# A two-layer graph network on eight cores: the hand-written order of the whole program redrawn, with larger loads, 64-row turns and a second buffer for the turned probabilities

## The chip, the cores and the metric

One Trainium2 chip, all 8 cores. Each core works on its own 4 of the 32 sequences and runs the same program; nothing is exchanged between cores. The metric is the device time of the slowest core in microseconds (us).

## What is computed

The reference, cut to what matters (B = 32 sequences of 256 tokens with 256 features, 8 heads of 32; `adj` is a 256 x 256 matrix of zeros and ones):

```python
def layer0(h, adj):                    # masked attention
    q, k, v = split(h @ Wq.T + bq), split(h @ Wk.T + bk), split(h @ Wv.T + bv)
    scores = einsum('bhqd,bhkd->bhqk', q, k) / sqrt(32)
    attn = softmax(where(adj == 0, -inf, scores), axis=-1)
    return merge(einsum('bhqk,bhkd->bhqd', attn, v)) @ Wo.T + bo

def layer1(h, adj):                    # sum over neighbours
    mi, mj = h @ W[:, :256].T, h @ W[:, 256:].T
    deg = adj.sum(axis=1)
    return deg[None, :, None] * (mi + b) + einsum('ij,bjo->bio', adj, mj)

h = maximum(layernorm(x), 0); x = x + layer0(h, adj)
h = maximum(layernorm(x), 0); x = x + layer1(h, adj)
```

## The kernel before

Everything is written by hand, engine by engine: each engine has one list of steps that it works through in order, and a step waits for counters (semaphores) that other engines raise. So the order of the lists is the schedule, and a step that waits holds back all that stands behind it on its engine. `n` is the sequence (0 to 3), `t` a tile of 128 tokens (two of them), `c` a chunk of 128 features, `h` a head, `u` a pair of heads.

For each sequence:

- VectorE takes the mean and variance (`gather_1`, `moments_1`), GpSimd raises the variance to the power -1/2 (`scale_1`), and VectorE or GpSimd normalises (`norm_1`).
- TensorE turns (transposes) the result with an identity matrix (`turn_input`, 4 matmuls with 128 x 128). ScalarE writes the rounded high part with the ReLU (`input_hi`), VectorE the rest (`input_lo`): every product with weights is made of three passes, high x high, high x low and low x high. The weights are split alike (`weight_hi`, `weight_lo`).
- TensorE projects (`project_q`, `project_k`, `project_v`, 12 matmuls with 256 columns each), ScalarE copies Q and K out of the accumulator banks with their biases, VectorE V.
- `scores` (for 4 heads; 8 matmuls in the list, 16 rows in the trace, since an f32 matmul leaves two). VectorE adds the mask and takes the minimum of the negated row (`row_minima`, L524), ScalarE takes the exponentials and their sums (`exps`, L320), TensorE turns them (`turn_probs`, 16 matmuls on 64 rows, two row groups side by side in two banks), ScalarE copies them to `PT` (`copy_probs`, L329), TensorE weighs V with them (`weigh`). The reciprocal sums are spread, turned (`turn_denominators`) and multiplied in (`normalise`).
- `project_out`, then the second layer in the same manner: `add_input`, `gather_2`, `moments_2`, `scale_2`, `norm_2`, `turn_hidden`, `hidden_hi`/`hidden_lo`, `neighbours` and `own` (12 matmuls each), `neighbours_hi`/`neighbours_lo`, `aggregate` (8 matmuls with the adjacency), `add_own`, `add_aggregate`, and the store by SyncE.

The four sequences are interleaved in the lists. There are 8 banks of 512 columns; `bank=` gives the bank of a step and `freed=` the counters after which it may be overwritten. Sequence 3 is worked in two halves of 128 tokens from `normalise` to the store, and so is the first turn of sequence 0. Loads are issued by SyncE in one list (L173 to L188): two halves of X[0], the identity, the weights k and q, the biases, X[1], the adjacency, the weight v, the three bias rows broadcast to all 128 partitions, X[2], the weights o, j, i, the turned adjacency, X[3]. Every row of a load is 1 KB long in memory. `PT` is one buffer, so `copy_probs` of a sequence waits until `weigh` of the one before has read it. `keep_busy` issues matmuls on zeros that nothing reads (L727). In ScalarE's list of before, `weight_hi('v')` (L356) stands ahead of `copy_k(0, 0)`, and in VectorE's `weight_lo('v')` (L611) ahead of `norm_1(1)`.

## Time and profile before

| what | us |
|---|---|
| median of 3 runs (lowest, highest) | 99.22 (98.12, 99.23) |
| span of the profiled execution, slowest core (core 3) | 100.0 |
| spans of its eight cores, 0 to 7 | 93.9, 96.4, 95.9, 100.0, 95.7, 93.7, 95.5, 98.5 |
| busy on core 3: PE, ACT, DVE, POOL | 86.1, 68.7, 63.6, 35.0 |
| chain that ended last: PE, DVE, DMA | 57%, 17%, 12% |

The span runs from the first to the last instruction of a core; the profiled execution has no time of its own shown beside its span. PE is TensorE, ACT ScalarE, DVE VectorE, POOL GpSimd, SP SyncE. The three runs lie 0.8 to 1.9 us below the profiled span.

### The profile page before, as it was taken

How to read it: one execution, taken by the hardware profiler on the slowest of the kernel's cores; microseconds unless marked ns; L12 is line 12 of the kernel's file. 1: busy time of each engine (PE TensorE's matmuls, PEld its weight loads, DVE VectorE, ACT ScalarE, POOL GpSimd, SP SyncE). 2: the span in 40 equal slices, each digit the busy share in tenths (PEclk: the TensorE clock that was granted, in tenths of full speed). 3: DMA queues.
4: the chain of work that ended last, by engine and by line, in shares of the span. 5: the costliest groups of instructions: out<-in, count | busy, mean ns of one | idle time of the engine just before them, and what ended most of it. 6: DMA issues, size and time to landing. Idle time of an engine off the chain costs nothing.

```text
span 100.0 us, 2563 instructions; the slowest of 8 cores (93.7 to 100.0 us)
## 1 busy us (share of the span) xinstructions
PE 86.1 (86%) x918; PEld 72.5 (72%) x918; DVE 63.6 (64%) x231; ACT 68.7 (69%) x191; POOL 35.0 (35%) x45
## 2 busy tenths in 40 slices
PE   5928494299999799998999999997899999999990
PEld 5908393259988697586988758896658984998880
DVE  0240712989627820959349995499679676879571
ACT  5025004564999999959999999999959997511410
POOL 1069310798999800004051200505115080055000
PEclk9995559555999999999999999999999999999999
DMA  2679897000000000000000000000300000030303
GB/s 68 158 168 240 197 297 273 34 9 7 0 3 3 0 0 0 7 0 7 0 0 0 0 0 7 0 3 0 104 7 10 0 0 0 7 105 3 105 0 105
DMA packets 4828, 4.81 MB, mean 48 GB/s; under 512 B 464, under 2 KB 4688, under 8 KB 4816
## 3 DMA queue, kind: packets, MB, share of 16 engines
q1 hardware_dynamic: 4816, 4.66, 16.4%
q8 instruction: 7, 0.11, 0.6%
q14 instruction: 5, 0.04, 0.1%
HBM read 3.61 MB, written 1.05 MB: 47 GB/s over the span
## 4 chain that ended last, share of the span: by engine, by line
PE 57%; DVE 17%; DMA 12%; issue 6%; SPq 3%; ACT 2%; DVEq 0%; ACTq 0%
PE banks L741 20%; DMA raw_v<-in_weights 12%; PE banks L733 11%; PE banks L788 9%; PE banks L814 6%; PE banks L749 5%; DVE PR L524 5%; PE banks L803 5%; SPq L168 3%; DVE XN L480 3%; PE banks L859 2%; ACT MJ L350 1%; DVE GT L498 1%; DVE raw_i L590 1%; DVE RDX L539 1%
## 5 line engine op out<-in xcount | busy, mean ns | idle before, releaser
L320 ACT ACTIVATE PR<-PR,MN 128x256 f32<-128x256 f32 x64 | 31.8, 508 | 1.5 <-DVE MN L524 1.4
L524 DVE CUSTOM_DVE_ANT_0 PR<-banks,mask 128x256 f32<-128x256 f32 x64 | 23.2, 417 | 7.0 <-PE banks L788 6.8
L329 ACT ACTIVATE PT<-banks 128x1024 f32<-128x1024 f32 x16 | 16.0, 1017 | 0.1
L320 ACT ACTIVATION_READ_ACCUMULATOR PR<-PR,MN 128x1 f32 x64 | 12.7, 199 | 0.0
L244 POOL TENSOR_TENSOR OT<-OF,OT 128x512 fp32r<-128x512 f32 x3 | 3.9, 1284 | 22.1 <-ACT OT L339 22.1
L749 PE MATMUL banks<-idn,XN 128*128 128x128 f32 x32 | 6.1, 310 | 5.8 <-DVE XN L480 5.3
L803 PEld LDWEIGHTS banks<-idn,PR 64*128 64x128 f32 x256 | 9.0, 139 | 2.4 <-issue 1.2
L803 PE MATMUL banks<-idn,PR 64*128 64x64 f32 x256 | 10.7, 227 | 0.0
L250 POOL TENSOR_TENSOR X<-X,deg_bias 128x512 f32<-128x512 f32 x4 | 5.1, 1280 | 15.6 <-DVE X L560 15.6
L733 PE MATMUL banks<-HT,split_k 128*128 128x256 f32 x48 | 8.7, 338 | 2.2 <-DVE HT L498 2.2
L788 PE MATMUL banks<-K,Q 32*128 32x256 f32 x128 | 10.1, 433 | 0.0
L733 PEld LDWEIGHTS banks<-HT,split_k 128*128 128x128 f32 x48 | 7.7, 238 | 3.3 <-issue 1.7
L469 DVE BATCH_NORM_STATS2 bn<-X 128x6 f32<-128x256 f32 x16 | 6.1, 415 | 5.7 <-DMA X<-in_x 5.6
L749 PEld LDWEIGHTS banks<-idn,XN 128*128 128x128 f32 x32 | 3.8, 154 | 7.6 <-issue 7.5
L727 PE MATMUL banks<-zeros 128*128 128x128 f32 x38 | 7.8, 368 | 1.0 <-DVE zeros L599 1.0
L814 PE MATMUL banks<-PT,V 128*32 128x256 f32 x128 | 8.1, 384 | 0.0
L727 PEld LDWEIGHTS banks<-zeros 128*128 128x128 f32 x38 | 7.1, 278 | 1.1 <-DVE zeros L599 1.0
L480 DVE TENSOR_SCALAR XN<-X,mv,rs 128x256 f32<-128x256 f32 x12 | 5.5, 487 | 3.6 <-POOL rs L210 3.6
L788 PEld LDWEIGHTS banks<-K,Q 32*128 32x128 f32 x128 | 6.3, 201 | 1.8 <-issue 1.1
L733 PE MATMUL banks<-HT,split_q 128*128 128x256 f32 x48 | 7.3, 306 | 0.0
L210 POOL TENSOR_TENSOR rs<-ve,minus_half 128x2 f32<-128x2 f32 (+1 forms) x10 | 6.9, 686 | 0.8
L240 POOL TENSOR_TENSOR X<-X,rows 128x512 f32<-128x512 f32 x4 | 5.3, 1334 | 5.2 <-DMA rows<-in_bias_rows 4.5
(65 smaller groups left out, 149.9 us busy)
## 6 DMA issues: line engine op xcount, KB each, us to landing
X<-in_x SPq DMA_DIRECT2D x3, 256.0 KB, 8.8
rows<-in_bias_rows SPq DMA_DIRECT2D x1, 384.0 KB, 12.1
X<-in_x SPq DMA_DIRECT2D x2, 128.0 KB, 2.9
raw_k<-in_weights SPq DMA_DIRECT2D x1, 256.0 KB, 4.8
raw_q<-in_weights SPq DMA_DIRECT2D x1, 256.0 KB, 5.6
adj_i<-in_adjacency SPq DMA_DIRECT2D x1, 256.0 KB, 8.1
raw_v<-in_weights SPq DMA_DIRECT2D x1, 256.0 KB, 11.7
raw_o<-in_weights SPq DMA_DIRECT2D x1, 256.0 KB, 12.5
```

The costliest lines, as they stand in the source:

```text
L210: pool.tensor_tensor(rs[:, span(t)], ve[:, span(t)], minus_half[:, span(t)], ALU.pow).then_inc(ok, 1)
L320: done = act.activation(PR[n][:, h, t], PR[n][:, h, t], ACT.Exp, scale=-1.0, bias=MN[n][:, h, t:t + 1], accum_out=DEN[n][:, h, t:t + 1])
L329: act.activation(PT[:, u], banks[:, bank:bank + 2], ACT.Copy).then_inc(pt_ok, 1)
L480: done = dve.tensor_scalar(dst[:, i], src[:, i], mv[:, i, 0:1], rs[:, i:i + 1], ALU.subtract, ALU.mult)
L524: done = dve.tensor_tensor_reduce(out=PR[n][:, h, t], in0=by_tile(bank, None)[:, t], in1=mask[:, t], scale=-SCALE, scalar=3e38, op0=ALU.ad ...
L727: pe.matmul(banks[:, bank, :P], zeros[:], zeros[:], start=True, stop=True)
L733: done = pe.matmul(dst[:, N * i:N * i + N], w[:, u, k, P * k_out:P * k_out + P], src[:, v, k], start=(m == 0), stop=(m == len(products) - 1))
L741: done = pe.matmul(by_tile(bank, t)[:, i], src[:, u, k, tokens(tile)], w[:, v, k], start=(m == 0), stop=(m == len(products) - 1))
L749: done = pe.transpose(in_chunks(bank, t)[:, c, P * i:P * i + P], src[:, tile, P * c:P * c + P], idn[:])
L788: done = pe.matmul(by_tile(banks_of_heads[a], None)[:, t], Q[n][rows_a, c, tokens(t)], K[n][rows_a, c], start=True, stop=True)
L803: done = pe.transpose(banks[:, bank + g, at_col:at_col + P // 2], PR[n][rows_g, h, t, tokens(k)], idn[rows_g, rows_g])
L814: done = pe.matmul(in_chunks(bank, None)[HD * a:HD * a + HD, c].rearrange("p (t g i) -> p t g i", t=TT, g=2), V[n][:, k, HD * h:HD * h + H ...
```

## The change

The computation is the same. What is done otherwise:

- All five lists, the banks and the engine of many copies are drawn anew. On VectorE instead of ScalarE: `weight_hi` of k and i; the copies of K for sequences 1, 2, 3 and of Q for 1 and 3; `copy_probs` (0,3), (1,3), (2,0); `copy_denominators` 1 and 2; `attended_hi` 0, 2 and 3. On GpSimd instead of VectorE: `norm_2(0)` and `weight_lo('v')`; on VectorE instead of GpSimd: `weight_lo('q')`. `copy_probs` (2,1) to (3,3) and the other exponentials stay on ScalarE.
- The weights, the adjacency, X and the output are laid out on the host so that each partition's 512 numbers are contiguous: a load has 128 rows of 2 KB.
- The identity is not loaded: GpSimd writes it (`affine_select`). The bias rows are loaded into one partition (3 KB) and spread by TensorE with a column of ones (`spread_rows`, two steps), and ScalarE copies them (`copy_rows`). The biases and the bias rows are issued by ScalarE, not SyncE.
- Five turns (of the input 2, the hidden 1, the denominators 1, 2, 3) are made as `turn_probs` is: 8 matmuls on 64 rows into two banks, next to a `turn_probs`.
- `PT` has two buffers.
- Sequence 3 is worked whole to its end, its store still in two parts, but both after the same counter.
- `keep_busy` has 13 matmuls and stands only ahead of the first projections (before: 19, of which 14 stood there and 5 later).
- The `+ eps` of the halves of sequence 0 is made by VectorE.

```diff
+        ones = sb("ones", [1, P])
-        PT = sb("PT", [P, PAIRS, 2, 2 * N])
+        PT = two("PT", [P, PAIRS, 2, 2 * N])
-                load(raw[w][:], weights[D * i:D * i + D].rearrange("(c p) o -> p c o", p=P), weight_loaded[w])
+                load(raw[w][:], weights[i], weight_loaded[w])
-            load(idn[:], ident, ident_loaded)
             load_weight(1, "k")
             load_weight(0, "q")
-            load(bias_cols[:], biases, bias_loaded)
-            load(rows[:], bias_rows.rearrange("(a s f) -> a s f", a=1, s=3).to_broadcast([P, 3, D]), rows_loaded)
...
+            pool.affine_select(idn[:], zeros[:], pattern=[[-1, P]], base=0, channel_multiplier=1,
+                               compare_op=ALU.not_equal, fill=1.0).then_inc(ident_set, 1)
...
+            act.dma_start(bias_cols[:], biases).then_inc(bias_loaded, N_DMA)
+            act.dma_start(row_line[:], bias_rows.rearrange("(a s f) -> a s f", a=1, s=3)).then_inc(rows_loaded, N_DMA)
...
+            def copy_probs(n, u, bank, others=False):
+                dve.wait_ge(t_mm, PAIRS * n + u + 1)
+                if others:
+                    await_other_engine(dve, pt_ok, PAIRS * n + u)
+                if n >= 2:
+
+                    dve.wait_ge(o_mm, FC * (n - 2) + u // 2 + 1)
+                dve.tensor_copy(PT[n][:, u], both(bank)).then_inc(pt_ok, 1)
...
+                        else:
+                            at_col = HALF * (len(tiles(t)) * c + i)
+                            for g in range(2):
+                                rows_g = slice(HALF * g, HALF * g + HALF)
+                                done = pe.transpose(banks[:, bank[g], at_col:at_col + HALF], src[rows_g, tile, P * c:P * c + P],
+                                                    idn[rows_g, rows_g])
...
+            def spread_rows(part, bank, freed=()):
+                pe.wait_ge(rows_loaded, N_DMA)
+                pe.wait_ge(ones_set, 1)
+                await_readers(freed)
+                if part == 0:
+                    pe.matmul(by_tile(bank, None), ones[:], row_line[:, :2], start=True, stop=True).then_inc(spread_mm, 1)
...
-            turn_input(2, bank=7, freed=((v_ok, 1),))
+            turn_input(2, bank=(2, 3), freed=((min_ok, 7), (k_ok, 3),))
```

ScalarE's list from its start to the first exponentials (`PR<-PR,MN`), before:

```order
L285 ACTIVATE split_k<-raw_k 128x512
L285 ACTIVATE split_q<-raw_q 128x512
L294 ACTIVATE HT<-banks 128x2x128 x2
L285 ACTIVATE split_v<-raw_v 128x512
L302 ACTIVATE K<-banks,bias_cols 128x256
L302 ACTIVATE Q<-banks,bias_cols 128x256 x2
L285 ACTIVATE split_o<-raw_o 128x512
L302 ACTIVATE K<-banks,bias_cols 128x256
L294 ACTIVATE HT<-banks 128x512
L285 ACTIVATE split_i<-raw_i 128x512
L285 ACTIVATE split_j<-raw_j 128x512
L320 ACTIVATE PR,DEN<-PR,MN 128x256 x2
```

The same stretch of the changed program:

```order
L353 ACTIVATE HT<-banks 128x2x128 x2
L344 ACTIVATE split_q<-raw_q 128x512
L363 ACTIVATE K<-banks,bias_cols 128x256
L363 ACTIVATE Q<-banks,bias_cols 128x256
L363 ACTIVATE K<-banks,bias_cols 128x256
L344 ACTIVATE split_v<-raw_v 128x512
L422 ACTIVATE rows<-banks 128x512
L344 ACTIVATE split_o<-raw_o 128x512
L344 ACTIVATE split_j<-raw_j 128x512
L353 ACTIVATE HT<-banks 128x512
L363 ACTIVATE Q<-banks,bias_cols 128x256
L381 ACTIVATE PR,DEN<-PR,MN 128x256 x14
```

The split of v has gone behind the copies of K and Q of sequence 0, the splits of k and i have gone to VectorE, and the splits of o and j still stand ahead of the first exponentials.

VectorE's list from the normalised sequence 0 (`XN<-X,mv_0,rs_0`) on, before:

```order
L480 TENSOR_SCALAR XN<-X,mv_0,rs_0 128x256 x2
L469 BN_STATS bn_1<-X 128x6 x2
L498 SCALAR_TENSOR_TENSOR HT<-banks,HT 128x2x128 x2
L475 BN_AGGR mv_1<-bn_1 128x2 x2
L458 TENSOR_REDUCE deg<-adj_i 128x2
L445 TENSOR_TENSOR split_v<-raw_v,split_v 128x512
L480 TENSOR_SCALAR XN<-X,mv_1,rs_1 128x256 x2
L469 BN_STATS bn_2<-X 128x6 x2
```

The same stretch of the changed program:

```order
L549 TENSOR_SCALAR XN<-X,mv_0,rs_0 128x256 x2
L510 CAST split_k<-raw_k 128x512
L573 SCALAR_TENSOR_TENSOR HT<-banks,HT 128x2x128 x2
L505 TENSOR_TENSOR split_q<-raw_q,split_q 128x512
L533 BN_STATS bn_1<-X 128x6 x2
L539 BN_AGGR mv_1<-bn_1 128x2 x2
L522 TENSOR_REDUCE deg<-adj_i 128x2
L518 TENSOR_SCALAR mask<-adj_i 128x512
L549 TENSOR_SCALAR XN<-X,mv_1,rs_1 128x256 x2
L533 BN_STATS bn_2<-X 128x6 x2
```

The low part of HT of sequence 0 no longer stands behind the statistics of X[1], and nothing of the weight v is left in this list.

TensorE's list of the changed program from the turn of the input 2 on (`idn,XN 128x64 x8` is the new form of a turn, `idn,PR` a `turn_probs`):

```order
L881 MATMUL banks<-idn,XN 128x64 x8
L936 MATMUL banks<-idn,PR 128x64 x16
L921 MATMUL banks<-K,Q 128x256 x8
L936 MATMUL banks<-idn,PR 128x64 x32
L859 MATMUL banks<-HT,split_k 128x256 x12
L921 MATMUL banks<-K,Q 128x256 x8
L936 MATMUL banks<-idn,PR 128x64 x16
L859 MATMUL banks<-HT,split_q 128x256 x12
```

Before, from the first `turn_probs` on:

```order
L803 MATMUL banks<-idn,PR 128x64 x16
L749 MATMUL banks<-idn,XN 128x128 x4
L788 MATMUL banks<-K,Q 128x256 x8
L741 MATMUL banks<-split_v,HT 128x256 x12
L803 MATMUL banks<-idn,PR 128x64 x16
L733 MATMUL banks<-HT,split_k 128x256 x12
L803 MATMUL banks<-idn,PR 128x64 x16
L733 MATMUL banks<-HT,split_q 128x256 x12
```

The turn of the input 2 has become eight small matmuls ahead of the first `turn_probs`, the projection of v for sequence 1 has moved ahead of it, and two `turn_probs` follow each other.

## Rows read from the trace of the kernel before

**Rows 1.** Spans and mean granted TensorE clock of the cores.
```profile
core 0: 93.9 us, clock 1.000
...
core 3: 100.0 us, clock 0.931
```

**Rows 2.** Timeline of core 3: start, length, instruction, idle before it.
```profile
16.27 0.63 ACT L285 ACTIVATE split_v<-raw_v 128x512 fp32r<-128x512 f32 x1 [6.88 <-DMA raw_v<-in_weights]
16.81 0.46 ACT L302 ACTIVATE K<-banks,bias_cols 128x256 f32<-128x256 f32 x1
16.93 0.69 DVE L445 TENSOR_TENSOR split_v<-raw_v,split_v 128x512 fp32r<-128x512 f32 x1 [4.08 <-ACT split_v L285]
20.39 2.09 PE L788 MATMUL banks<-K,Q 32*128 32x256 f32 x16
20.49 0.60 ACT L294 ACTIVATE HT<-banks 128x512 fp32r<-128x512 f32 x1 [0.86 <-PE banks L749]
23.50 0.51 ACT L320 ACTIVATE PR<-PR,MN 128x256 f32<-128x256 f32 x1 [1.38 <-DVE MN L524]
```

**Rows 3.** The same of core 0.
```profile
10.29 0.63 ACT L285 ACTIVATE split_v<-raw_v 128x512 fp32r<-128x512 f32 x1 [1.17 <-DMA raw_v<-in_weights]
10.74 1.62 PE L733 MATMUL banks<-HT,split_k 128*128 128x256 f32 x6 [1.59 <-DVE HT L498]
15.64 1.15 PE L788 MATMUL banks<-K,Q 32*128 32x256 f32 x16
18.59 0.51 ACT L320 ACTIVATE PR<-PR,MN 128x256 f32<-128x256 f32 x1 [1.06 <-DVE MN L524]
```

**Rows 4.** DMA queues of core 3; issues: name, count, KB each, median us to landing.
```profile
DMA packets 4828, 4.81 MB, mean 48 GB/s; under 512 B 464, under 2 KB 4688, under 8 KB 4816
...
raw_j<-in_weights SPq DMA_DIRECT2D x1, 256.0 KB, 10.6
```

**Rows 5.** Timeline of core 3: SP issues its first load and raw_j.
```profile
0.73 0.86 SPq L168 DMA_DIRECT2D X<-in_x  x2
...
8.71 1.80 SPq L168 DMA_DIRECT2D raw_j<-in_weights  x1
```

**Rows 6.** Stretches of core 0: us, busy (x instructions) of PE, PEld, DVE, ACT, POOL, clock, DMA, GB/s.
```profile
18.60:93.90 75.30, 69.48 (x834) 57.78 (x832) 53.25 (x202) 60.88 (x177) 23.99 (x27) 1.00 0.05 16
91.20:93.90 2.70, 0.00 (x0) 0.00 (x0) 0.48 (x2) 0.00 (x0) 0.00 (x0) 1.00 0.29 97
```

**Rows 7.** PE's timeline on core 0 from its middle to its end.
```profile
29.41 1.70 PE L733 MATMUL banks<-HT,split_q 128*128 128x256 f32 x12
31.04 0.71 PE L803 MATMUL banks<-idn,PR 64*128 64x64 f32 x16
31.68 0.66 PE L749 MATMUL banks<-idn,RDX 128*128 128x128 f32 x4
32.27 1.15 PE L788 MATMUL banks<-K,Q 32*128 32x256 f32 x16
61.45 0.60 PE L727 MATMUL banks<-zeros 128*128 128x128 f32 x4
...
86.56 0.39 PE L727 MATMUL banks<-zeros 128*128 128x128 f32 x2
```

**Rows 8.** Waits of PE on core 0, 18 to 94: us in total, times, longest.
```profile
PE banks L749 <- DVE RDX L539: 0.9, 1, 0.9
...
PE banks L749 <- DVE XN L480: 0.2, 1, 0.2
```

**Rows 9.** Groups of core 3 by form: xcount, busy us, mean ns, idle before.
```profile
L329 ACT ACTIVATE PT<-banks 128x1024 f32<-128x1024 f32 x16 | 16.0, 1017 | 0.1
L512 DVE TENSOR_TENSOR V<-banks,rows 128x512 f32<-128x512 f32 x4 | 2.8, 688 | 1.7 <-PE banks L741 1.7
L450 DVE CAST adjT_r<-adjT_i 128x512 fp32r<-128x512 int32 x1 | 0.4, 422 | 0.0
L597 DVE TENSOR_TENSOR raw_j<-banks,raw_j 128x256 f32<-128x256 f32 x2 | 0.8, 424 | 0.1
```

More of the change, by code:

```diff
@@ L715, in _ @@
+            add_aggregate(2, bank=0)
+            add_aggregate(3, bank=7)
         @block.tensor
@@ L903, in _ @@
-            turn_denominators(1, bank=1, freed=((pt_ok, 8),))
-            weigh(1, 0, bank=2)
-            weigh(1, 1, bank=2)
-            turn_probs(2, 0, bank=5, freed=((min_ok, 22), (min_ok, 23),))
-            neighbours(0, bank=1, freed=((r_ok, 2),))
-            turn_probs(2, 1, bank=3, freed=((min_ok, 21),))
-            own(0, bank=2, freed=((of_ok, 2),))
-            scores(3, 0, (0, 5, 6, 7), freed=((pt_ok, 9), (v_ok, 4), (min_ok, 24),))
-            aggregate(0, bank=1)
-            project_out(1, bank=2, freed=((mib_ok, 1),))
@@ L922, in _ @@
-            turn_probs(3, 1, bank=4, freed=((of_ok, 3), (min_ok, 29),))
-            keep_busy(1, bank=6, freed=((min_ok, 30),))
-            own(1, bank=7)
-            project_out(2, bank=6)
-            neighbours(1, bank=7, freed=((mib_ok, 2),))
-            turn_probs(3, 2, bank=2, freed=((pt_ok, 13),))
-            turn_probs(3, 3, bank=0)
-            turn_denominators(3, bank=4, freed=((pt_ok, 14),))
-            weigh(3, 0, bank=5)
-            weigh(3, 1, bank=5)
-            aggregate(1, bank=7)
@@ new lines, in _ @@
+            turn_probs(1, 1, bank=(4, 5), freed=((r_ok, 1),))
+            project_k(3, bank=3, freed=((min_ok, 18),))
+            scores(2, 1, (6, 1, 2, 7), freed=((of_ok, 1), (pt_ok, 5), (min_ok, 19),))
+            spread_rows(1, bank=0, freed=((min_ok, 20),))
+            project_out(0, bank=3, freed=((k_ok, 5),))
+            project_q(3, bank=1, freed=((min_ok, 22),))
+            project_v(2, bank=2, freed=((min_ok, 23),))
+            turn_probs(1, 2, bank=(4, 5), freed=((pt_ok, 6),))
@@ new lines, in _ @@
+            project_v(3, bank=5, freed=((min_ok, 25),))
+            turn_hidden(0, bank=0, freed=((min_ok, 26),))
+            project_out(1, bank=1, freed=((min_ok, 27),))
+            scores(3, 1, (3, 4, 2, 6), freed=((pt_ok, 12), (min_ok, 28),))
+            weigh(2, 0, bank=7)
+            weigh(2, 1, bank=7)
+            turn_probs(3, 0, bank=(0, 1), freed=((gt_ok, 1), (x1_ok, 2),))
+            turn_denominators(2, bank=(3, 4), freed=((min_ok, 30),))
+            neighbours(0, bank=2, freed=((min_ok, 31),))
@@ new lines, in _ @@
+            own(0, bank=3, freed=((r_ok, 3),))
+            turn_probs(3, 1, bank=(4, 5))
+            turn_probs(3, 2, bank=(6, 7), freed=((min_ok, 32), (of_ok, 3),))
+            project_out(2, bank=0, freed=((pt_ok, 13),))
+            turn_probs(3, 3, bank=(2, 3), freed=((mj_ok, 1), (mib_ok, 1),))
+            turn_hidden(1, bank=(6, 7), freed=((pt_ok, 15),))
+            turn_denominators(3, bank=(4, 5))
+            weigh(3, 0, bank=1)
+            weigh(3, 1, bank=1)
+            aggregate(0, bank=0, freed=((x1_ok, 3),))
@@ L951 @@
+            neighbours(1, bank=7)
+            project_out(3, bank=1)
+            turn_hidden(2, bank=0)
+            own(1, bank=7, freed=((mj_ok, 2),))
+            aggregate(1, bank=1, freed=((x1_ok, 4),))
+            own(2, bank=0)
+            turn_hidden(3, bank=7)
+            neighbours(2, bank=2)
+            neighbours(3, bank=7)
+            own(3, bank=1)
+            aggregate(2, bank=0, freed=((mib_ok, 3),))
+            aggregate(3, bank=7)
 def kernel(x, adj, L0_gnn_Wq, L0_gnn_bq, L0_gnn_Wk, L0_gnn_bk, L0_gnn_Wv, L0_gnn_bv, L0_gnn_Wo, L0_gnn_bo,
```

635 lines of the change are left out of this document (355 added, 280 removed).

## The prediction

> **What bounds the kernel now.** I read the spans of the cores first, since the time is that of the slowest. Core 0 has 93.9 and core 3 100.0 [rows 1], although all run one program: something outside the program decides 6 us. So I compared two cores. On core 3 the first exponentials start at 23.50, on core 0 at 18.59 [rows 2, 3]; from there to the end it is 100.0 - 23.5 = 76.5 on the one and 93.9 - 18.6 = 75.3 on the other. The difference is made almost wholly before the first exponentials; the 1.2 left goes with the lower of TensorE's two clocks, at which core 3 still runs shortly before (the first scores take 2.09 against 1.15 [rows 2, 3]). So time = start of the exponentials + 75.3.
>
> The start: on core 3 ScalarE waits 6.88 us for the weight v to land, up to 16.27, and the copy of K of sequence 0, which needs nothing of v, stands behind it and comes at 16.81. VectorE waits 4.08 for the same split before it may normalise sequence 1 [rows 2]. On core 0 v is there at 10.29 [rows 3].
>
> The rest: on core 0 PE is busy 69.48 of the 75.3 us after the first exponentials, ACT 60.88, DVE 53.25 [rows 6]. PE's own waits in it add up to 2.7 us (five of them, from 0.9 to 0.2) [rows 8], and it fills 1.6 us with matmuls on zeros (four places, first and last in rows 7). It ends at 91.2, and 2.7 us follow [rows 6], in which the last addition and the store are done. Useful PE work after the first exponentials is then 75.3 - 2.7 - 2.7 - 1.6 = 68.3 us. PE bounds this part, ACT follows closely, and DVE has 22 us to spare.
>
> **The start, changed.** ScalarE no longer waits for v before K, and no longer for k and q before the input. What stands last ahead of the exponentials is the split of j, then the high part of input 1 and the copy of Q. On core 3, j was issued at 8.71 and landed 10.6 later, at 19.3 [rows 4, 5]. The changed list carries 2309 KB up to and with j, where the old one carried 2754 (bias rows, 384 KB, and identity, 64 KB, are gone). At the same rate from the first issue at 0.7 [rows 5], j lands at 0.7 + 18.6 x 2309/2754 = 16.3. Behind it: split 0.63, high part 0.60, copy of Q 0.46 [rows 2], handovers 0.1: exponentials at 18.1 on the slow core, 5.4 earlier than 23.5. Bounds: 21.1 if j still lands at 19.3, and 17 if it lands early, for then the chain of core 0 decides. There the first projection starts at 10.74 [rows 3]; its input has been waiting for the weights k and q and for the statistics of X[1], which no longer stand ahead of it. I put it at 8.9, and scores at 13.5 instead of 15.64 [rows 3]. The lists then need until about 17, because ScalarE has seven short steps to do. The packets of 1 KB (4688 of 4828 are under 2 KB [rows 4]) become 2 KB; no row shows what that gives, so I take nothing for it and keep the lower bound.
>
> The Trainium skill, page "DMA: Bandwidth & Descriptors", section Specifications, asks for at least 512 B per transfer for full rate, so it expects nothing of 2 KB instead of 1 KB. By it j would land at 16.3 from the fewer bytes alone, or at 19.3 if the bytes are not what holds it up (rival 1); no run here has both sizes.
>
> The identity made by GpSimd is in no row. An average GpSimd instruction lasts 23.99/27 = 0.9 [rows 6]; from both sides it is 0.1 to some 4 us, and it has GpSimd to itself from 1.0 until the first power of the input, after 4 us, so nothing; past that it delays the first turn by the rest. The bias rows spread by TensorE lie in the wait for the copy of Q of chunk 0.
>
> **After the first exponentials, on PE.** Base 68.3. A turn of four blocks lasts from 31.68 to 32.27, 0.59; a turn of the probabilities does eight blocks in 31.68 - 31.04 = 0.64 [rows 7]. A 64-row turn of four blocks should take 0.32: five of them save 5 x 0.27 = 1.3. Its other end: no overlap outside a `turn_probs`, 16/8 of 0.59, that is +2.9 for five. I take -1.3, as each stands beside a `turn_probs`. The second `spread_rows` adds 0.5 (the four rows at 61.45 are two such f32 matmuls of 128 columns in 0.60 [rows 7]; this one has 256). Project_k(1) is now behind the first exponentials (+1.6, rows 7: 29.41 to 31.04) and project_v(0) ahead of them (-1.6). Work: 67.5.
>
> Waits and fill: 4.3 before. The five late `keep_busy` matmuls stood in waits, so taking them out alone gives nothing. What the new lists make of the waits no row shows. From below 1 us (a list without holes), from above 10 (VectorE, next part). By the nearest rows, the same lists' 4.3, I keep 4.3.
>
> ACT loses 3 copies of probabilities of 1.02 [rows 9], five of K or Q (two of 0.46 each), two of denominators and three of OT (0.6 as the high part, [rows 2]), 10.7 us in all, so it has 50 of 75 us. It stops being a neighbour of the bound. DVE takes them over: a 512-wide copy from a bank is 0.69, a 256-wide one 0.42, so 1024 wide is near 1.23 (bounds 1.0, which ScalarE needs, and 2.5, twice that); 3 x 1.23 + 7 x 0.69 + 4 x 0.42 (from SBUF, [rows 9]) = 10.2. Three row minima fall before the first exponentials, one pair of norms goes to GpSimd, halves are joined: -3. DVE comes to about 60.5 of 75. The double PT removes waits of ScalarE for `weigh`; ScalarE now has slack, so nothing.
>
> The end: the halves end in a last addition of 0.42 and a store of half the output that could start before; whole, the addition is 0.69 against twice 0.42 [rows 9] and both stores are issued behind it, 0.43 more. 2.7 becomes 3.4. The chain of sequence 3 behind project_out (addition 0.69, two statistics and two norms at 0.42 [rows 9], two GpSimd steps at 0.9 [rows 6]: 4.2 us) is covered by turn_hidden(2), own(1), aggregate(1) and own(2): 0.6 + 1.6 + 1.1 + 1.6 = 4.9 us of PE by rows 7. If that cover were short, each missing us would be paid once.
>
> **Sum.** 18.1 + 67.5 + 4.3 + 3.4 = 93.3 us of span on the slowest core, against 100.0. The median of the runs lies 0.8 below the profiled span, so **92.5 us**. The fast cores gain less, some 93.9 to 92.
>
> **The rivals.**
> 1. *The loads come no sooner.* The transfers on the slow cores are held up by other cores' traffic, and j lands at 19.3 as before: exponentials at 21.1, and 21.1 + 75.2 = 96.3, less 0.8: 95.5. For it: v is there 6 us later on core 3 than on core 0 with the same bytes [rows 2, 3]. Against: 16% fewer bytes. The Trainium skill's page "DMA: Bandwidth & Descriptors", section Specifications, would agree with this one as far as the row length goes.
> 2. *No holes.* With ACT relieved, waits shrink to 1.3, and j lands early: 17 + 67.5 + 1.3 + 3.4 = 89.2, less 0.8: 88.4. For it: PE has its largest waits on DVE steps queued behind ACT's. Against: DVE gets 10 us more.
> 3. *VectorE becomes a second bound, no change.* If its 22 us of waits stay (each is for PE or ACT) and its work is 60.5, the part after the first exponentials takes 82.5, and the time is 18.1 + 82.5 - 0.8 = 99.8.
> 4. *Slower: VectorE's queue holds the row minima back.* Two copies of probabilities stand in a row ((1,3) and (2,0)) behind a copy of denominators, each waiting for the turn just issued; then the minima of sequence 3, behind which ScalarE and scores of the same banks wait. If each of the 13 moved copies adds 0.3 of handover to the chain on top of rival 3, that is +3.9: 103.7. It decides once VectorE's idle after the first exponentials exceeds 23.5 us (18.1 + 60.5 + 23.5 - 0.8 = 101.3).
> 5. *The lists do the same work at another place.* If input 1 waits for X[1] rather than v, the start gains 2 instead of 5.4: 96. I hold it within rival 1.
>
> **Chances.** Forecast (91 to 94.5) 0.50; rival 1 (with 5) 0.20; rival 2 0.18; rival 3 0.08; rival 4 0.04. A measurement of this kernel tells about 2% from no change, so faster is below 97.2, slower above 101.2: faster 0.88, same 0.08, slower 0.04. The range goes from 89.3 (three quarters of the way to rival 2) to 96.8 (rival 1 and what a low clock in the first 25 us would add, up to 2 us, as scores and projections of core 3 show).
>
> **What the changed profile would show.** The cores' spans within 2.5 us of each other; the first exponentials at 17 to 18.5 on all; ScalarE's last wait before them for j or for PE, none for v. PE's waits after it near 4 us, eight-matmul turns at 0.32, ACT near 57 busy, DVE near 73. 3.4 us from PE's last matmul to the end. Wrong would be: first exponentials beyond 20 on a core (rival 1), PE waiting on VectorE copies for more than 6 us (rivals 3 and 4), or five turns that take 0.6 each.

## The result, and the profile after

The changed kernel takes 88.78 us (median of 4 runs, 87.54 to 90.04), the kernel before beside it 99.0 us: a ratio of 0.891, 95% interval 0.879 to 0.903. It is faster, as forecast, but by more: 92.5 was predicted, and the measured median lies below the lower end of the range, 89.3. (Medians are over all runs, while ratios leave out executions in which part of the chip ran visibly behind the rest, so a median can lie higher than its ratio says, and for two of the kernels below, the one with q first and the one with 1 KB rows and the wait, too little was left for a ratio.)

The spans of the cores, to be read against [rows 1]:

```profile
core 0: 85.4 us, clock 1.000
...
core 5: 85.5 us, clock 0.999
core 6: 88.2 us, clock 0.981
core 7: 85.4 us, clock 1.000
```

Seven cores are within 0.5 us of each other (85.4 to 85.9), and one is 2.5 late; before, they were spread over 6.3. In the changed kernel a run's time is the span of its slowest core and 1.8 us more: this execution has 90.04 for a span of 88.2, the others 88.51 for 86.7, 89.06 for 87.2, 87.54 for 85.7. In the runs of the kernel before it is 2.1 to 2.2 us more.

The packets and core 6's first loads, against [rows 4]:

```profile
DMA packets 2751, 4.36 MB, mean 49 GB/s; under 512 B 433, under 2 KB 945, under 8 KB 2738
...
raw_k<-in_weights SPq DMA_DIRECT2D x1, 256.0 KB, 4.6
raw_q<-in_weights SPq DMA_DIRECT2D x1, 256.0 KB, 6.0
...
raw_v<-in_weights SPq DMA_DIRECT2D x1, 256.0 KB, 7.2
raw_o<-in_weights SPq DMA_DIRECT2D x1, 256.0 KB, 7.9
raw_j<-in_weights SPq DMA_DIRECT2D x1, 256.0 KB, 8.1
```

j takes 8.1 us from issue to landing where it took 10.6, and SyncE issues it at 4.95, not at 8.71 [rows 5]: so it lands at about 13.1, not 19.3, and more of that is the earlier issue than the faster transfer. ScalarE waits for neither v nor j on any core. PE on core 0 up to the first exponentials, against [rows 3]:

```profile
8.19 1.70 PE L859 MATMUL banks<-HT,split_k 128*128 128x256 f32 x12 [0.78 <-POOL split_k L289]
9.72 0.88 PE L859 MATMUL banks<-HT,split_q 128*128 128x256 f32 x6
10.53 1.12 PE L1001 MATMUL banks<-row_line,ones 1*128 1x512 f32 x2
11.23 1.28 PE L921 MATMUL banks<-K,Q 32*128 32x256 f32 x16
12.45 0.66 PE L876 MATMUL banks<-idn,XN 128*128 128x128 f32 x4
12.86 0.96 PE L859 MATMUL banks<-HT,split_q 128*128 128x256 f32 x6
```

And ScalarE's there (same columns), the last three of eight steps that it works through without a wait from 10.70 on, and the first exponentials:

```profile
12.95 0.64 ACT L344 ACTIVATE split_j<-raw_j 128x512 fp32r<-128x512 f32 x1
13.47 0.60 ACT L353 ACTIVATE HT<-banks 128x512 fp32r<-128x512 f32 x1
13.95 0.49 ACT L363 ACTIVATE Q<-banks,bias_cols 128x256 f32<-128x256 f32 x1
14.30 0.53 ACT L381 ACTIVATE PR<-PR,MN 128x256 f32<-128x256 f32 x1
```

The first projection starts 2.5 us earlier than before, and 12 of its matmuls take 1.70, where six took 1.62. The scores come at 11.23 (15.64), the first exponentials at 14.30 (18.59). From there on, on core 0, against [rows 6, 8]: the stretch up to PE's last matmul, and the rest; then all of PE's waits in it.

```profile
14.30:81.90 67.60, 65.98 (x850) 56.44 (x849) 61.45 (x210) 52.02 (x158) 30.66 (x32) 1.00 0.03 10
81.90:85.40 3.50, 0.00 (x0) 0.00 (x0) 0.69 (x1) 0.00 (x0) 0.00 (x0) 1.00 0.43 150
```

```profile
PE banks L867 <- DVE MN L641: 1.0, 1, 1.0
PE banks L936 <- DVE MN L641: 0.3, 1, 0.3
PE banks L881 <- POOL XN L272: 0.2, 1, 0.2
```

PE waits 1.5 us in three places instead of 2.7 in five, and has no late matmuls on zeros. Behind its last matmul stand 3.5 us. ScalarE has 52 of 71 us, VectorE 62.

Core 6, the late one: first ScalarE's split of q, then VectorE's norm of sequence 1 and GpSimd's split of v, then PE:

```profile
8.17 0.63 ACT L344 ACTIVATE split_q<-raw_q 128x512 fp32r<-128x512 f32 x1 [0.53 <-DMA raw_q<-in_weights]
```

```profile
12.10 1.71 DVE L549 TENSOR_SCALAR XN<-X,mv,rs 128x256 f32<-128x256 f32 x2 [0.61 <-POOL rs L247]
```

```profile
12.40 1.27 POOL L289 TENSOR_TENSOR split_v<-raw_v,split_v 128x512 fp32r<-128x512 f32 x1 [0.33 <-ACT split_v L344]
```

```profile
13.96 0.93 PE L876 MATMUL banks<-idn,XN 128*128 128x128 f32 x4 [1.18 <-DVE XN L549]
14.54 1.63 PE L859 MATMUL banks<-HT,split_q 128*128 128x256 f32 x6
15.97 2.29 PE L867 MATMUL banks<-split_v,HT 128*128 128x256 f32 x12
```

The stretch behind the gap, with its granted clock (last but two):

```profile
13.90:17.00 3.10, 3.04 (x15) 3.07 (x16) 3.10 (x14) 1.33 (x3) 3.10 (x3) 0.54 0.10 40
```

On the seven other cores the norm takes 0.73 or 0.74. Here its second half ends at 13.81, just behind the split, which ends at 13.67. PE idles 1.18 us for it, and its granted clock in the next 3.1 us is 0.54, so mostly the lower level, 1.2 GHz, instead of 2.4: six in 1.63 instead of 0.96, twelve in 2.29 instead of 1.57. Exponentials start at 16.64, 2.3 later than on core 0. Of this, 1.5 is there when the turn of input 1 starts (13.96, 12.45): the norm starts 0.85 later and is 1.0 longer, and core 0 had some slack. The other 0.8 passes between the turn and the exponentials, at the lower clock. The norm starts late because q does: its load takes 6.0 us here (5.1 on core 0), ScalarE waits 0.53 for it, and VectorE does q's low part ahead of the norm, while GpSimd's split of v does not depend on q and keeps its time. So this late core begins with a late load after all, of q and not of v or j.

In all that follows two numbers of each core are compared: when its first exponentials start, and what is behind them (its span less that start). Behind them it is 75.3 us before and 70.8 to 71.1 after, on the cores at full clock.

### The profile page after: what moved, and what is told of

Read it like the earlier page. It is cut to its first block, busy times and chain, and to the rows that moved or that the text cites. A ratio compares the mean times of both kernels' runs of the same rounds, so it can differ in the third digit from the quotient of the medians.

```text
span 88.2 us, 2568 instructions; the slowest of 8 cores (85.4 to 88.2 us)
## 1 busy us (share of the span) xinstructions
PE 79.0 (89%) x930; PEld 68.0 (77%) x930; DVE 72.0 (82%) x243; ACT 59.2 (67%) x170; POOL 37.2 (42%) x44
## 3 DMA queue, kind: packets, MB, share of 16 engines
HBM read 3.15 MB, written 1.05 MB: 48 GB/s over the span
## 4 chain that ended last, share of the span: by engine, by line
PE 77%; DVE 11%; DMA 3%; issue 3%; POOL 2%; DVEq 0%
PE banks L867 26%; PE banks L859 14%; PE banks L921 10%; PE banks L936 9%; PE banks L947 7%; PE banks L992 4%; PE banks L876 3%; DMA X<-in_x 3%; DVE PR L641 3%; DVE deg_bias L528 2%; DVE XN L549 2%; POOL split_k L289 1%; PE banks L881 1%; PE banks L1001 1%; DVE bn L533 1%
## 5 line engine op out<-in xcount | busy, mean ns | idle before, releaser
L392 ACT ACTIVATE PT<-banks 128x1024 f32<-128x1024 f32 x13 | 13.1, 1020 | 1.3 <-PE banks L936 1.2
L381 ACT ACTIVATION_READ_ACCUMULATOR PR<-PR,MN 128x1 f32 x64 | 12.4, 194 | 0.0
L936 PE MATMUL banks<-idn,PR 64*128 64x64 f32 x256 | 10.1, 226 | 0.3 <-DVE MN L641 0.3
L921 PE MATMUL banks<-K,Q 32*128 32x256 f32 x128 | 9.3, 399 | 0.3 <-DVE Q L591 0.2
L252 POOL TENSOR_SCALAR ve<-mv 128x2 f32<-128x2 f32 x7 | 1.9, 269 | 17.9 <-DVE mv L539 17.8
L302 POOL TENSOR_TENSOR OT<-OF,OT 128x512 fp32r<-128x512 f32 x3 | 3.9, 1291 | 10.1 <-DVE OT L620 9.6
L859 PE MATMUL banks<-HT,split_k 128*128 128x256 f32 x48 | 6.8, 290 | 0.8 <-POOL split_k L289 0.8
L867 PE MATMUL banks<-split_o,OT 128*128 128x256 f32 x48 | 6.5, 285 | 1.0 <-DVE MN L641 1.0
L867 PE MATMUL banks<-split_v,HT 128*128 128x256 f32 x48 | 7.1, 303 | 0.0
L867 PEld LDWEIGHTS banks<-split_o,OT 128*128 128x128 f32 x48 | 5.9, 188 | 1.6 <-issue 1.6
L859 PEld LDWEIGHTS banks<-HT,split_k 128*128 128x128 f32 x48 | 6.0, 188 | 1.5 <-POOL split_k L289 1.0
L867 PEld LDWEIGHTS banks<-split_v,HT 128*128 128x128 f32 x48 | 6.8, 213 | 0.1
L859 PEld LDWEIGHTS banks<-HT,split_q 128*128 128x128 f32 x48 | 6.7, 206 | 0.1
```

What stands on the lines that cost most here:

```text
L302: pool.tensor_tensor(OT[n][:, LO, :, tokens(t)], OF[n][:, :, tokens(t)], OT[n][:, HI, :, tokens(t)].bitcast(F32), ALU.subtract).then_inc(o ...
L381: done = act.activation(PR[n][:, h, t], PR[n][:, h, t], ACT.Exp, scale=-1.0, bias=MN[n][:, h, t:t + 1], accum_out=DEN[n][:, h, t:t + 1])
L392: act.activation(PT[n][:, u], both(bank), ACT.Copy).then_inc(pt_ok, 1)
L859: done = pe.matmul(dst[:, N * i:N * i + N], w[:, u, k, P * k_out:P * k_out + P], src[:, v, k], start=(m == 0), stop=(m == len(products) - 1))
L867: done = pe.matmul(by_tile(bank, t)[:, i], src[:, u, k, tokens(tile)], w[:, v, k], start=(m == 0), stop=(m == len(products) - 1))
L921: done = pe.matmul(by_tile(banks_of_heads[a], None)[:, t], Q[n][rows_a, c, tokens(t)], K[n][rows_a, c], start=True, stop=True)
```

## The experiments: what made the start early

**The lists of before with the new layout** (rows of 2 KB for weights, adjacency, X and output; nothing else):

```diff
-                load(raw[w][:], weights[D * i:D * i + D].rearrange("(c p) o -> p c o", p=P), weight_loaded[w])
+                load(raw[w][:], weights[i], weight_loaded[w])
```

> The kernel before with the new layout alone (2 KB rows). Row length matters: v lands on cores 3 and 7 at 13 instead of 16.3, time 96. Row length doesn't: v at 16 on the slow cores and 98.5 to 99.5 us.

98.8 us, ratio 0.997 (0.988 to 1.005). Packets under 2 KB fall from 4688 to 1104. v's split now starts between 10.5 and 12.4 on all cores (before: 10.3 to 16.3), and the first exponentials at 18.0 to 20.8 (before: 18.4 to 23.5); 75.2 us follow on the cores at full clock. The time stays. Nor can the earlier v be put down to the rows: the kernel before without its late matmuls on zeros (below) has rows of 1 KB, and in its profiled execution v's split starts between 10.7 and 13.6. The split at 16.3, from which I argued, belongs to one execution of the kernel before, whose slowest core has 100.0 us, while its median stands for about 97.

**The lists of before with only the steps for v moved back** (`weight_hi('v')` behind `input_hi(1)`, `weight_lo('v')` behind `input_lo(1)`):

> The kernel before with the splits of the weight v moved alone: ScalarE's high part behind the high part of input 1, VectorE's low part behind its low part. If what was lost on the slow cores is the steps queued behind v, the first exponentials on cores 3 and 7 move from 23 to about 20 (then the splits of o, i and j hold them, at 19.3) and the time goes to 96 to 97. If the late landing itself (o and j too) is what counts, it stays at 98.5 to 99.5.

100.5 us, ratio 1.008 (0.993 to 1.024). The first exponentials lie at 19.7 to 20.7 on all cores, the spans at 95.9 to 98.5, and 75.9 to 78.1 us follow, so more than before. The wait for v is gone from in front of K, and nothing is gained: o, i and j stand ahead of the exponentials still, and v's split has joined them. My reading of the kernel before rested on this wait; taken out by itself it is worth nothing.

**The lists of before with the start in the new order** (among others, splits of o, i, j behind the first exponentials, low parts of input 0 ahead of the statistics of X[1]):

```diff
+            exps(0, 0)
             weight_hi('o')
             weight_hi('i')
             weight_hi('j')
-            exps(0, 0)
```

> The kernel before with the start of its lists in another order, on the same engines and with the same loads: the high parts of input 0 ahead of the split of q, the low parts ahead of the statistics of X[1], the mask earlier, the splits of v, o, i, j and the statistics of X[2] and X[3] off the way to the first exponentials. Theory (the order of the lists at the start is what was worth most): first exponentials from 18.4 to 23.5 down to 14.5 to 16, and since the rest takes 75.3 us, spans of 90 to 92 and 93 us of time. Rival (the new layout, the broadcast or the banks are needed for it): first exponentials stay at 18 or later, over 97 us.

102.1 us, ratio 1.040 (1.032 to 1.048). The first exponentials come at 14.63 on core 3, four us earlier than on the earliest core before, and at 14.8 to 18.3 on the others. Behind them stand 79.7 us on core 3 instead of 75.3, and 81.1 to 83.3 on the others, whose mean clocks are 0.947 to 0.982. PE on core 3:

```profile
22.72 0.63 PE L749 MATMUL banks<-idn,XN 128*128 128x128 f32 x4 [2.87 <-POOL XN L227]
```

The norm of sequence 2 comes from GpSimd behind the additions of bias and the splits of o and i, which had been early enough when the start was late. **With it moved ahead of them** (`scale_1(2)` and `norm_1(2)` ahead of `add_out_bias(0)` on GpSimd, the statistics of X[2] ahead of the low part of input 1 on VectorE):

> The kernel before with the early start of b_start, but with the normalisation of input 2 kept early too (statistics of X[2] ahead of the first row minima on VectorE; its scale and norm ahead of the bias additions and the splits of o and i on GpSimd). Theory 1 (an early start counts once what feeds the next steps moves with it; b_start lost it to a wait of TensorE for the norm of input 2): first exponentials near 15 to 16 and 75 to 76 us behind them on a full-speed core, spans of 90 to 92 there. Theory 2 (the old lists can't use an early start, only redrawn ones can): 78 to 80 behind the first exponentials, spans of 94 or more.

97.7 us, ratio 0.983 (0.975 to 0.990). First exponentials at 15.9 to 18.5, spans 93.3 to 95.3, 76.7 to 78.0 behind the first exponentials. So the old lists can use only a part of an early start: in them, "time = start of the exponentials + 75.3" is not a law, the 75.3 grows by 1.4 to 4.4 on cores at full clock as the start comes forward.

**The changed kernel with the two old orders in its start** (high part of q ahead of the input's, statistics of X[1] ahead of the low parts of the input):

```diff
+            weight_hi('q')
             input_hi(0, 0, bank=0)
             input_hi(0, 1, bank=7)
-            weight_hi('q')
...
+            gather_1(1)
             input_lo(0, 0, bank=0)
             input_lo(0, 1, bank=7)
             weight_lo('q')
-            gather_1(1)
```

> The changed kernel with the two orders of the old start back: the split of q ahead of the high parts of input 0 on ScalarE, and the statistics of X[1] ahead of the low parts on VectorE. Theory (these two waits for loads are the step of the start that I sized too small): first exponentials 1.5 to 3 us later than 14.3 and as much on the time, 91. Rival (the start is held by TensorE's speed and ScalarE's list): within 0.5 us.

93.94 us (90.61 to 94.66). On core 0 PE idles, then runs slow (granted clock 0.61 from 9.18 to 12.70):

```profile
9.18 2.23 PE L859 MATMUL banks<-HT,split_k 128*128 128x256 f32 x12 [1.79 <-DVE HT L573]
11.21 1.48 PE L859 MATMUL banks<-HT,split_q 128*128 128x256 f32 x6
```

The projection starts 1.0 later (on other cores up to 2.0), and its 18 matmuls end 2.1 later, since they take 3.5 instead of 2.4. First exponentials at 16.7 to 17.8, spans 87.6 to 88.8, and behind the first exponentials the same 71 us. Core by core these two orders, within the first steps of ScalarE and VectorE, are worth 1.8 to 3.3 us, leaving out core 6, which was late already; on core 0 it is 2.4, about half of it TensorE's clock.

## The experiments: what the loads are worth

**The changed kernel with rows of 1 KB**, **with a broadcast load** (384 KB to all partitions behind v, read by nothing: a load added, nothing left out), and **with both**:

> The changed kernel with the old layout in memory: 256 rows of 1 KB per load instead of 128 of 2 KB; orders, banks and the missing broadcast stay. Theory 1 (row length makes the loads land sooner): the split of j moves from 13 us to 15 or later on the slow cores, first exponentials from 14.3 to 16 or later, time near 91. Theory 2 (the order of the lists and the fewer bytes did it): first exponentials stay within 0.5 of 14.3 to 15, time within 1% of 88.8.

> The changed kernel with one load more, the 384 KB broadcast of the bias rows to all partitions, behind the weight v as in the kernel before; it goes to a buffer that nothing reads. Theory 1 (the broadcast, 384 reads of the same 3 KB, held up the loads behind it): splits of o and j at 16 or later on cores 3 and 7, first exponentials at 17 to 18, time 91 to 92. Theory 2 (it only adds its bytes): j lands 1.2 us later, which is within ScalarE's slack or costs up to 1 us: 89 to 90.

> The changed kernel with both loads undone, rows of 1 KB and the broadcast of 384 KB that nothing reads. Alone they cost 0.043 and 0.033 in the ratio to the kernel before. Theory 1 (both act through the same lateness of X[1], q, o and j on the slowest core): together 93 to 95 us. Theory 2 (only chance of the low clock): 91 to 92 as each alone.

| | us | ratio | first exponentials | spans |
|---|---|---|---|---|
| after | 88.78 | 0.891 (0.879 to 0.903) | 14.3 to 16.6 | 85.4 to 88.2 |
| 1 KB rows | 92.25 | 0.934 (0.925 to 0.943) | 14.5 to 18.5 | 85.4 to 91.0 |
| broadcast | 91.58 | 0.924 (0.915 to 0.932) | 15.6 to 18.4 | 86.4 to 90.1 |
| both | 91.12 | 0.917 (0.908 to 0.926) | 15.7 to 18.4 | 86.4 to 89.2 |

Behind the first exponentials all four have 71 us on the cores at full clock. With the broadcast ScalarE waits on seven of eight cores for the load of o, which the changed kernel shows on one core with 0.21. On core 3:

```profile
13.84 0.63 ACT L348 ACTIVATE split_o<-raw_o 128x512 fp32r<-128x512 f32 x1 [0.79 <-DMA raw_o<-in_weights]
```

There j is split at 14.51, where the changed kernel has 13.08, and the exponentials are as much later. Whether its 384 KB or its form as a broadcast cost this was not tried. The same layout that gave the old lists nothing is worth over 4% to the new ones, and the two do not add. The Trainium skill, page "DMA: Bandwidth & Descriptors", section Specifications, asks for 512 B per transfer for full rate; by that figure 1 KB rows would have lost nothing, and the time shows otherwise on these lists. The best core is at 85.4 with either layout; the loss is on single cores. Core 5 with 1 KB rows:

```profile
12.88 2.67 DVE L551 TENSOR_SCALAR XN<-X,mv,rs 128x256 f32<-128x256 f32 x2 [0.61 <-POOL rs L249]
```

```profile
12.87 1.26 POOL L291 TENSOR_TENSOR split_v<-raw_v,split_v 128x512 fp32r<-128x512 f32 x1
14.09 1.31 POOL L298 TENSOR_TENSOR X<-X,rows 128x512 f32<-128x512 f32 x1
15.63 1.27 POOL L298 TENSOR_TENSOR X<-X,rows 128x512 f32<-128x512 f32 x1 [0.23 <-DVE XN L551]
```

The norm's two halves end behind one GpSimd step each, and PE idles 2.44 before the turn; then its clock is at the lower level for 5 us:

```profile
15.60:20.60 5.00, 4.90 (x26) 4.71 (x26) 4.09 (x21) 3.03 (x11) 3.56 (x5) 0.50 0.02 3
```

On VectorE the norm stands behind the low part of q, and q takes 6.8 us from issue to landing on this core where it took 4.6 on core 5 of the changed kernel; the split of v hangs on K's copy instead, so a late q pushes the norm into it (on core 3 it was a late X[1]). It is long (1.70 to 2.68) on five of the eight cores with 1 KB rows, on one with 2 KB rows, and on none with 1 KB rows and the broadcast, so one execution does not tell how often. The page "SBUF — State Buffer" of the Trainium skill, section "SBUF: two separate sides", calls the port pair that VectorE and GpSimd share an exclusive lock: whichever starts first has it for its whole instruction, and the other is blocked. It concerns, by the same section, VectorE's instructions in a 2-port mode or with two inputs in SBUF; its section "Who interferes with whom" has `tensor_scalar` among those that can enter such a mode. The trace agrees for the norm, a `tensor_scalar`: 0.73 alone, 1.71 with one GpSimd step beside it, 2.67 with two, each time ending 0.14 or 0.15 behind the step on whose end it hangs. The trace of before had this too (the norm of sequence 1 took 1.68 to 1.70 on six of its eight cores, on core 0 beside an addition of the bias), and I had not seen it.

TensorE's gap ahead of the turn does not decide its clock alone. On core 7 with 1 KB rows it is almost as long as on core 5, 2.25, and on core 3 it is 1.18 as on core 6 of the changed kernel. Both keep the granted clock at 1.00 behind it. Core 7:

```profile
14.50 0.63 PE L878 MATMUL banks<-idn,XN 128*128 128x128 f32 x4 [2.25 <-DVE XN L551]
14.88 0.96 PE L861 MATMUL banks<-HT,split_q 128*128 128x256 f32 x6
```

From the turn to the first exponentials it is 1.8 us on both, as on core 0 of the changed kernel, against 2.7 on its core 6 and 2.8 on core 5 here.

## The experiments: the wait for GpSimd's step

**GpSimd's split of v waits until VectorE has normalised input 1**, with 2 KB and with 1 KB rows:

```diff
             scale_1(1)
+            pool.wait_ge(xn1_ok, entered(1))
             weight_lo('v')
```

> The changed kernel with one more wait: GpSimd's split of v waits until VectorE has normalised input 1. Theory (the late cores come from GpSimd's split of v running beside VectorE's norm of input 1, which then takes 1.7 or 2.7 instead of 0.73, and from TensorE's lower clock after the gap): the norm takes 0.73 on all 8 cores, first exponentials within 14.0 to 15.1 on all, spans 85 to 86.3, time 87.3, ratio to before 0.88. Rival (it is one event like another, cores are late at random): some core still at 87 or more, ratio 0.89 as without it.

> The same wait, and rows of 1 KB instead of 2 KB. Theory A (rows of 1 KB cost by themselves, since q and v land later: q's split at 8.95 instead of 8.17): first exponentials 0.5 to 1 later than with 2 KB on the cores where q is late, spans 86 to 87, ratio 0.89. Theory B (almost all of the cost of 1 KB rows was the long norm, 1.7 to 2.7 on five cores, and the clock after it): norm 0.73 on all cores, spans 85 to 86.5, ratio within 0.01 of a_wait. Rival C (the cost is in the loads as such): ratio 0.93 as before, spans up to 90.

With 2 KB rows: 87.99 us, ratio 0.892 (0.883 to 0.900), norm 0.73 or 0.74 on all eight cores, first exponentials 14.1 to 15.1, spans 85.5 to 86.3, but 71.2 to 71.5 us behind them, 0.3 to 0.4 more than without the wait. No core is late in the profiled run; the ratio itself is not told apart from that without the wait. With 1 KB rows: 89.97 us (88.12 to 90.39), norm 0.73 on all cores, seven cores at 85.5 to 86.7, one at 88.6:

```profile
9.54 2.93 PE L862 MATMUL banks<-HT,split_k 128*128 128x256 f32 x12 [2.02 <-POOL split_k L291]
```

There the weight k itself landed late (VectorE waits 1.16 for it), PE idled 2.02 and then ran at a granted clock of 0.50. So the wait mends the long norm with either layout, and takes the median with 1 KB rows from 92.25 to 89.97. Whether 1 KB rows cost anything beyond it stays open: the medians differ by 2.0, but one of the four runs with 1 KB rows took 88.12, as with 2 KB. And k landing late is not a matter of the rows alone: with 2 KB rows VectorE waits 0.50 for it on one core of the kernel with two matmuls on zeros (below), and PE's first projection runs as slowly there (12 in 2.93).

## The experiments: what shortened the rest

**Before, without the five late `keep_busy` matmuls:**

> The kernel before without the five late matmuls on zeros. My sum took nothing for them: from first exponentials to the end still 75.3 (75.0 to 75.5). If they were on the path, 74 to 74.5.

98.26 us, ratio 0.999 (0.995 to 1.003), 75.3 us behind the first exponentials. They stood in waits, as the prediction said.

**The changed kernel with the three copies of probabilities back on ScalarE** (`others=True` dropped for (0,3), (1,3), (2,0), each at its old place in ScalarE's list):

> The changed kernel with the three copies of probabilities that went to VectorE back on ScalarE. If ScalarE's relief took the waits of TensorE from 4.3 to 1.5 us, this brings back about a third to a half of it: +1 us (89.8). If VectorE's load now holds TensorE back, it is faster by up to 1 us. If neither, within 0.4 us.

93.91 us, ratio 0.920 (0.913 to 0.927). 72.8 to 73.3 us behind the first exponentials, 2.2 more, where I expected 1. (Three cores of its profiled execution also start late, behind a slow first projection that this edit does not touch.) PE's waits on core 1, the larger ones:

```profile
PE banks L867 <- DVE MN L644: 1.3, 1, 1.3
PE banks L947 <- ACT PT L392: 1.2, 1, 1.2
...
PE banks L921 <- ACT Q L363: 0.3, 1, 0.3
```

ScalarE is busy 54.6 of 73.3 us on core 0, so it has 18.7 to spare as an average, and still holds PE back: PE's waits there are 3.3 us instead of 1.5. Relieving it removed waits at the places where its list was dense.

**With the five 64-row turns as four 128-row matmuls again**, and **with one PT** (and the counters that one buffer needs):

```diff
-            turn_input(2, bank=(2, 3), freed=((min_ok, 7), (k_ok, 3),))
+            turn_input(2, bank=2, freed=((min_ok, 7), (k_ok, 3),))
...
-        PT = two("PT", [P, PAIRS, 2, 2 * N])
+        PT = [sb("PT", [P, PAIRS, 2, 2 * N])] * B
```

> The changed kernel with the five 64-row turns made as before (four matmuls of 128 x 128 into one bank), all else the same. By my sum they save 0.27 us each, so this is 1.3 us slower (90.1). If they save nothing on the path, within 0.3 us of 88.8.

> The changed kernel with a single PT, so that each copy of probabilities waits for the weighing of the sequence before. If the second buffer removes waits, 0.5 us or more slower; my prediction took nothing for it: within 0.3 us.

With 128-row turns 91.32 us, ratio 0.908 (0.902 to 0.914), 71.9 to 72.2 behind the first exponentials on the four cores that start them before 15: about 1.05 more. On the three that start at 15.4 to 16.0 it is 71.5 to 71.6, so 0.5 more. Two of the small turns on core 0, after:

```profile
63.29 0.71 PE L936 MATMUL banks<-idn,PR 64*128 64x64 f32 x16
63.90 0.46 PE L881 MATMUL banks<-idn,XN 64*128 64x64 f32 x8
64.24 0.46 PE L881 MATMUL banks<-idn,RDX 64*128 64x64 f32 x8
```

From start to start a turn takes 0.34, against 0.59 in [rows 7] (0.32 was predicted). With one PT 89.91 us, ratio 0.904 (0.899 to 0.909), 71.5: 0.45 more, in a wait of PE of 0.6 for PT's copy on VectorE. I had put it at nothing.

## The experiments: TensorE's longest wait, and the gap at the start

The longest wait left, 1.0 us of PE ahead of `project_out(1)`, is for a bank that VectorE's row minima of sequence 3 read late. **They go ahead of the denominators and the degree bias:**

```diff
+            row_minima(3, 2, bank=1)
             denominators(2)
-            degree_bias()
-            row_minima(3, 2, bank=1)
             row_minima(3, 3, bank=2)
             spread_reciprocals(2)
             copy_v(3, bank=5)
+            degree_bias()
```

> The changed kernel with VectorE's row minima of sequence 3, heads 2 and 3, ahead of the reciprocals and the degree bias (0.6 + 0.24 us). TensorE's longest wait, 1.0 us for the minimum that frees the bank of project_out of sequence 1, should go: 0.8 us faster (88.0) if TensorE's queue is the path to the end; no change if the wait only moves to the next step.

89.72 us, ratio 0.884 (0.877 to 0.890). The wait is gone and 69.7 us follow the first exponentials at full clock, 1.3 less. But three cores were late at the start (core 5: its split of q came late, its norm took 2.68, and its span is 89.7). **With matmuls on zeros in the gaps of the start** (three ahead of `project_k(0,0)` and four ahead of `turn_input(1)`; then only two at the second place), **and with the wait of GpSimd instead:**

> The changed kernel with the early row minima and with 7 matmuls on zeros more: 3 ahead of the first projection and 4 between the first scores and the turn of input 1, where TensorE stood still for over 1 us on core 6. If the 2 to 4 us by which the slowest core is behind the fastest come from TensorE at the lower of its clocks after that gap, the cores come together at 84 to 85 and the time goes to 86. If they come from the loads, nothing is gained over the early minima alone.

> a_min_first with two matmuls on zeros between the first scores and the turn of input 1. If keeping TensorE at work there is enough to hold its clock, spans within 84.2 to 85.5 and a time of 86 to 86.5, 0.5 less than with the seven matmuls. If two are too few, single cores stay at 86.5 or more.

> a_min_first with one wait more: GpSimd takes the low part of v only after VectorE has normalised input 1. Theory (what makes single cores slow is that GpSimd's split of v and VectorE's norm run at the same time, the norm takes 1.7 us instead of 0.73, TensorE stands still over 1.2 us and then runs at half its clock): no norm of input 1 over 0.8 us, no mean clock under 0.99 on any core, all spans within 84 to 85.5, time 86. Rival (the late cores are late by their loads): norms at 0.73, but one or two cores still at 86.5 or more and clocks of 0.98.

| | us | ratio | spans |
|---|---|---|---|
| seven matmuls on zeros | 87.57 | 0.888 (0.881 to 0.895) | 84.7 to 85.6 |
| two | 88.65 | 0.890 (0.884 to 0.898) | 84.4 to 86.9 |
| the wait | 87.88 | 0.880 (0.873 to 0.887) | 84.1 to 85.2 |

With the wait all eight norms take 0.73 or 0.74, the clock is at least 0.993 on each core, and 70.0 to 70.4 us follow first exponentials at 14.0 to 15.0. It has the lowest ratio of all kernels here, 0.880 against 0.891 of the change as it stands; the intervals overlap, so a lead of 1% is not shown. The seven matmuls cost the early cores 0.7 (first exponentials at 14.9 and later); in exchange a norm of 1.73 on core 0 costs it only 0.9 us of span. With two, the late core (86.9) has a norm of 0.74 and starts late behind k, as said above.

## Why the prediction was too slow

It had 18.1 + 67.5 + 4.3 + 3.4 = 93.3 us of span on the slowest core, less 0.8. Core 6 has 88.2: 16.6 to its first exponentials (1.5 less than predicted) and 71.6 behind them (3.6 less than 75.2). On the other cores the start is 3.2 to 3.8 less than predicted. The offset went the other way, +1.84 instead of -0.8 (+2.6), and the profiled execution lies 1.3 above the median. Together 92.5 - 1.5 - 3.6 + 2.6 - 1.3 = 88.7.

- **The start (18.1, "loads last").** The step that failed is the one that made j's landing the end of the chain. j is split at 12.95 on core 0 and 13.21 on core 6, not at 16.3: it is issued 3.8 us earlier than before and takes 8.1 us from issue, not 10.6, and I had scaled its time from the very first issue by bytes. I had also taken it from core 3; on core 0 of before j is issued at 6.97 and lands 6.6 later, at 13.6, 3.3 before its split. The lists then do not "need until about 17": ScalarE's last eight steps take 3.6 us. I had the first projection at 8.9 and it came at 8.2; I had scores at 13.5 and they came at 11.2, because I left TensorE at the pace of [rows 3] (six matmuls in 1.62, though the granted clock reads 1.00 there, and why they were slow stays open), while behind an idle of 0.78 instead of 1.59 it ran 12 in 1.70. The run with q first shows the lower clock behind a longer idle. The wait for v, from which I had read the start of before, was worth nothing by itself.
- **One late core.** I expected loads to make it (rival 1, v 6 us late). It was a wait that no semaphore shows, VectorE's norm against GpSimd's split of v, which the change had moved to GpSimd; what brought the two together was a load, but that of q. Rival 1 as stated is refuted for the changed kernel: j was in time on every core. Loads that ScalarE or VectorE wait for ahead of the exponentials do appear in its variants, o with the broadcast, k on single cores with rows of 1 and of 2 KB.
- **Waits and fill (4.3 kept).** This is the other step that failed. They shrank to 1.5: this is rival 2, "no holes" (1.3), which I had given 0.18. Its reason, ScalarE relieved, is the larger share: putting three copies back costs 2.2. I kept the old sum because "no row shows" another; yet I had counted that ScalarE would lose 10.7 us, and its waits could not stay the same with that. What taking out the fill alone gives was read rightly (0.999).
- **PE's work (67.5).** It is 66.1. The small turns (-1.3) measured -0.5 to -1.1 in what they save, the second `spread_rows` (+0.5) 0.6; k(1) and v(0) changed sides as said. What was off is the base: it held 0.3 of fill and 0.4 of gaps too short for a row, and the same 256 matmuls of `turn_probs` now take 10.1 instead of 10.7 us and the 32 of `aggregate` 4.3 instead of 4.7. Why is not shown.
- **The double PT** (0) is worth 0.45. **The tail** (3.4) measured 3.5, and the cover of sequence 3's chain held: PE has no wait there.
- **The offset.** I read "median less profiled span" from one kernel, and so mixed two things: a run's time is its own slowest span and some 2 us more, and the profiled execution of before happened to be a slow one (its span is 100.0, while with 2.1 to 2.2 a median of 99.0 stands for about 96.9). With +1.84 my own terms would have given 95.1, not 92.5: this slip hid part of the error in the others, which is 5.1 us in all.
- **Rivals 3 and 4** (VectorE the bound) fell: VectorE has 62 busy of 71 us, near the 60.5 predicted, but its idle time went from 22 to 9 us: idle time that is waiting for PE disappears when PE comes sooner.

What stays open: how much the redrawn lists give in each place that no experiment touched (the whole sequence 3, the joined halves, the moved copies of K and Q), why k and q land late on single cores, and what makes TensorE's clock fall behind one gap and not behind another of the same length.

## What to carry to other kernels

When a change relieves an engine by 10 us, don't keep the old sum of waits because no row shows the new one: name each wait's releaser and ask whether it stood behind the work that goes away. An early start is worth only what the lists behind it can use, so test it with the next step that becomes late (here GpSimd's norm) moved as well. Look for instructions that take longer than their kind beside a neighbour engine (0.73 and 1.71 here): no wait shows them, and a gap ahead of TensorE can cost more than its length: here 0.8 to 1.0 us more up to the exponentials, and 0.5 to 1.5 behind them, where the clock fell, and nothing more where it did not.

## What the runs showed of the hardware that I had not expected

- A VectorE normalisation of 2 x 256 columns in SBUF takes 0.73 us, 1.7 with one GpSimd step beside it and 2.7 with two; VectorE's row minima, which read a bank and SBUF, kept their 0.41 beside GpSimd's additions, and its statistics of two tiles (`BATCH_NORM_STATS2`, 2 x 256 columns) kept their 0.74 beside the split of v.
- Behind some idle stretches TensorE ran at its lower level, 1.2 GHz: granted clock 0.54 in the 3.1 us behind a gap of 1.18, 0.50 in the 5 us behind one of 2.44; six matmuls of 256 columns took 1.63 instead of 0.88 to 0.96. Behind gaps of 1.18 and 2.25 on two other cores it stayed at 1.00. With seven more matmuls on zeros, ahead of the first projection and of `turn_input(1)`, the mean clock was 0.996 or more on all cores.
- 1 KB rows instead of 2 KB change nothing in the best core (85.4 with both) and cost 3.5 us in the median time, which is that of the slowest core, on lists that use each load as it lands; on the old lists the same step was worth 0.3% (0.988 to 1.005).
